# Keeping both parts of the first-layer expert weights in a DRAM scratch and fetching them per tile

### Which function is being tuned?

```python
x = x + gnn(layernorm(x), edge_index, node_vec, ...)   # node degrees, four features, two small layers
# the expert layer, on the new x
xn = layernorm(x) * gamma + beta
logits = xn @ Wr + br
top_vals, top_idx = jax.lax.top_k(logits, 2)
w = softmax(top_vals)                                  # scattered to w_full[node, e]
for e in range(8):
    h = gelu(xn @ W1[e] + b1[e])
    y = y + (h @ W2[e] + b2[e]) * w_full[..., e, None]
out = x + y
```

### Which lines change?

Ahead of everything, each expert's first-layer weights are now brought to a staging buffer, split (the high part by ScalarE, the low part by GpSimd, into the `w1cur` buffers) and stored to a DRAM scratch `w1_parts`, 1 MB per expert. In the expert stage ScalarE issues one DMA per tile, two tiles ahead, that fetches both parts (128 rows of 8 KB). The copy on ScalarE and the subtractions on VectorE and GpSimd are gone from the tile loop, and so is the fence that went with GpSimd's subtraction. Layer 1 waits for the DMA.

```diff
-        w1r = sb("w1r", [P, E * EW], F32)
+        w1_parts = nc.dram_tensor("w1_parts", (E * P, 2 * EW), F32).ap()
+        w1_stage = sb("w1_stage", [P, 2, EW], F32)
...
+                    sp.wait_ge(S["w1_low"], 2 * i + b - 1)
+                    sp.dma_start(w1_parts[bass.ds((2 * i + b - 2) * P, P), :],
+                                 w1cur[:, b, :, :].rearrange("p q n -> p (q n)").bitcast(F32)).then_inc(w1_stored[b], 16)
+                    sp.dma_start(w1_stage[:, b, :].rearrange("p (k h) -> p k h", k=KD),
+                                 w1_dram[bass.ds(2 * i + b, 1)].rearrange("a p k h -> p (a k) h")).then_inc(stage_w1[b], 16)
...
+                    pool.wait_ge(S["w1_high"], e + 1)
+                    pool.tensor_tensor(w1cur[:, b, 1, :], w1_stage[:, b, :], w1cur[:, b, 0, :].bitcast(F32), ALU.subtract).then_inc(S["w1_low"], 1)
...
-            low_weights(0, 0, 1)
-            low_weights(1, 1, 2)
-            scatter(GROUPS - 2, 0, 4)
-            low_weights(2, 0, 3)
-            low_weights(3, 1, 4)
-            scatter(GROUPS - 2, 4, GROUP)
+            scatter(GROUPS - 2)
...
             for s in range(8):
-                send_y(s, s % 4, 2 * s + 5)
-                low_weights(s + 4, s % 2, 2 * s + 6)
+                send_y(s, s % 4, s + 1)
                 if s < GROUP:
                     scatter(GROUPS - 1, s, s + 1)
             with pool.Fori(2, SLOT_TILES // 4 - 1) as i:
                 for q in range(4):
-                    send_y(4 * i + q, q, 8 * i + 2 * q + 5)
-                    low_weights(4 * i + q + 4, q % 2, 8 * i + 2 * q + 6)
+                    send_y(4 * i + q, q, 4 * i + q + 1)
...
-            with act.Fori(0, E // 2) as i:
+            def high_parts(i, b):
+                act.wait_ge(stage_w2[b], 16 * i + 16)
+                act.copy(w2h[:, bass.ds((2 * i + b) * EW, EW)], stage[b]).then_inc(S["w2_high"], 1)
+                act.wait_ge(stage_w1[b], 16 * i + 16)
+                if later(i, 1):
+                    act.wait_ge(w1_stored[b], 16 * i)
+                act.copy(w1cur[:, b, 0, :], w1_stage[:, b, :]).then_inc(S["w1_high"], 1)
...
-            def high_weights(s, b, e):
+            def load_weights(s, b, e):
                 if later(s, 2):
                     act.wait_ge(S["h_ps"], KH * (s - 1))
-                act.copy(w1cur[:, b, 0, :], w1r[:, bass.ds(e * EW, EW)]).then_inc(S["wcur_high"], 1)
+                act.dma_start(w1cur[:, b, :, :].rearrange("p q n -> p (q n)").bitcast(F32),
+                              w1_parts[bass.ds(e * P, P), :]).then_inc(w1cur_in[b], 16)
...
                 gelu(s, b, 3)
+                if to_come > 2:
+                    e = act.value_load(slot_ei[0:1, bass.ds(s + 2, 1)], min_val=0, max_val=E - 1)
+                    load_weights(s + 2, b, e)
                 if to_come > 1 and later(s, 1):
                     tanh(s + 1, 1 - b)
                 if later(s, 2):
                     scale_y(s - 2, (q - 2) % 4)
-                if to_come > 2:
-                    e = act.value_load(slot_ei[0:1, bass.ds(s + 2, 1)], min_val=0, max_val=E - 1)
-                    high_weights(s + 2, b, e)
...
-            def low_weights(s, b, e):
+            def first_bias(s, b, e):
 
                 if later(s, 2):
                     dve.wait_ge(S["h_ready"], KH * (s - 1))
-                dve.tensor_copy(b1cur[:, b, :], b1t[:, bass.ds(e * KH, KH)])
-                dve.wait_ge(S["wcur_high"], s + 1)
-                dve.tensor_tensor(w1cur[:, b, 1, 0:H], w1r[:, bass.ds(e * EW, H)], w1cur[:, b, 0, 0:H].bitcast(F32),
-                                  ALU.subtract).then_inc(S["wcur_low0"], 1)
+                dve.tensor_copy(b1cur[:, b, :], b1t[:, bass.ds(e * KH, KH)]).then_inc(S["b1_ready"], 1)
...
-            def layer1(s, b):
+            def layer1(s, b, next_in):
                 pe.wait_ge(S["xt_ready"], s + 1)
-                pe.wait_ge(S["wcur_low0"], s + 1)
-                pe.wait_ge(S["wcur_low1"], s + 1)
+                pe.wait_ge(w1cur_in[b], next_in - 16 * b)
```

More of the change, by code:

```diff
@@ L36 @@
     dst_in small_in gnn_in zeroed numbers consts prep_done spare_sent bias_moved rows_zeroed
-    beta_bc_ready w1_in b1_in b2_in mix_ps mix_copied mix_split mix_placed wrg_ready
-    w2_high w2_low onehot onehot_used degree sqrt_in sqrt_out feats_ready feat_kept
+    beta_bc_ready b1_in b2_in mix_ps mix_copied mix_split mix_placed wrg_ready
+    w1_high w1_low w2_high w2_low onehot onehot_used degree sqrt_in sqrt_out feats_ready feat_kept
     pool_step dve_step
@@ L41 @@
     u_ready ut_ps ut_ready logit_ps logits_read mask_ready pos_ps dest_ready fill_ready early_table late_table
-    pads_sent wcur_high wcur_low0 wcur_low1
+    pads_sent
     xt_ps xn_ready xth_ready xt_ready lead_step lead_ready tanh_ready weight_ready h_ps h_ready hth_first hth_second htl_ready
-    y_ps yb_ready y_ready y_sent carried
+    b1_ready y_ps yb_ready y_ready y_sent carried
 """.split()
@@ L246, in gnn_ffn_kernel @@
         stage_w2 = [sem(f"s_stage_w2_{b}") for b in range(2)]
+        stage_w1 = [sem(f"s_stage_w1_{b}") for b in range(2)]
         xg_in = [sem(f"s_xg_in{r}") for r in range(2)]
+        w1cur_in = [sem(f"s_w1cur_in{r}") for r in range(2)]
+        w1_stored = [sem(f"s_w1_stored{r}") for r in range(2)]
         block = ctx.enter_context(nc.Block())
         w2_dram = w2.rearrange("e (k p) d -> e p k d", p=P)
+        w1_dram = w1.rearrange("e (k p) h -> e p k h", p=P)
         def node_parts(dram, first, count):
@@ L287, in _ @@
             sp.dma_start(gb[:, 1, :], beta.rearrange("(k p) -> p k", p=P)).then_inc(S["small_in"], 16)
-            for k in range(KD):
-                sp.dma_start(w1r[:, :].rearrange("p (e k h) -> p e k h", e=E, k=KD)[:, :, k, :],
-                             w1[:, k * P:(k + 1) * P, :].rearrange("e p h -> p e h")).then_inc(S["w1_in"], 16)
             for b in range(2):
                 sp.dma_start(stage[b].rearrange("p (k d) -> p k d", k=KH), w2_dram[b]).then_inc(stage_w2[b], 16)
+                sp.dma_start(w1_stage[:, b, :].rearrange("p (k h) -> p k h", k=KD), w1_dram[b]).then_inc(stage_w1[b], 16)
             sp.dma_start(wr_raw, wr.rearrange("(k p) e -> p k e", p=P)).then_inc(S["gnn_in"], 16)
@@ L331, in _ @@
                                  w2_dram[bass.ds(2 * i + b, 1)].rearrange("a p k d -> p (a k) d")).then_inc(stage_w2[b], 16)
+                    sp.wait_ge(S["w1_low"], 2 * i + b - 1)
[3 more added lines that the diff above has]
+                                 w1_dram[bass.ds(2 * i + b, 1)].rearrange("a p k h -> p (a k) h")).then_inc(stage_w1[b], 16)
+            for b in range(2):
+                sp.wait_ge(S["w1_low"], E - 1 + b)
+                sp.dma_start(w1_parts[(E - 2 + b) * P:(E - 1 + b) * P, :],
+                             w1cur[:, b, :, :].rearrange("p q n -> p (q n)").bitcast(F32)).then_inc(w1_stored[b], 16)
             sp.wait_ge(S["mix_split"], 1)
@@ L539, in _ @@
                 for q in range(4):
-                    send_y(4 * i + q, q, 8 * i + 2 * q + 5)
-                    low_weights(4 * i + q + 4, q % 2, 8 * i + 2 * q + 6)
+                    send_y(4 * i + q, q, 4 * i + q + 1)
             for q in range(4):
-                send_y(SLOT_TILES - 4 + q, q, 2 * SLOT_TILES - 3 + q)
+                send_y(SLOT_TILES - 4 + q, q, SLOT_TILES - 3 + q)
         @block.scalar
         def _(act):
-            with act.Fori(0, E // 2) as i:
+            def high_parts(i, b):
[5 more added lines that the diff above has]
+                act.copy(w1cur[:, b, 0, :], w1_stage[:, b, :]).then_inc(S["w1_high"], 1)
+            for b in range(2):
+                high_parts(0, b)
+            with act.Fori(1, E // 2) as i:
                 for b in range(2):
-                    act.wait_ge(stage_w2[b], 16 * i + 16)
-                    act.copy(w2h[:, bass.ds((2 * i + b) * EW, EW)], stage[b]).then_inc(S["w2_high"], 1)
+                    high_parts(i, b)
             act.wait_ge(S["small_in"], 32)
@@ L605, in tanh @@
                 act.activation(half_tanh[:, b, :], lead[:, b, 1, :], ACT.Tanh, scale=0.5).then_inc(S["tanh_ready"], 1)
-            def high_weights(s, b, e):
+            def load_weights(s, b, e):
                 if later(s, 2):
                     act.wait_ge(S["h_ps"], KH * (s - 1))
-                act.copy(w1cur[:, b, 0, :], w1r[:, bass.ds(e * EW, EW)]).then_inc(S["wcur_high"], 1)
+                act.dma_start(w1cur[:, b, :, :].rearrange("p q n -> p (q n)").bitcast(F32),
+                              w1_parts[bass.ds(e * P, P), :]).then_inc(w1cur_in[b], 16)
             def gelu(s, b, m):
                 act.wait_ge(S["h_ps"], KH * s + m // 2 * 2 + 2)
+                if m == 0:
+                    act.wait_ge(S["b1_ready"], s + 1)
                 if later(s, 2):
@@ L645, in expert_step @@
                     scale_y(s - 2, (q - 2) % 4)
-                if to_come > 2:
```

(16 more changed lines are left out.)

### What does the profiler show before the change?

How to read it: one execution, slowest core, us unless ns; L and a number is a source line. 1 busy time by engine, 2 the same in 40 slices (tenths; PEclk the granted TensorE clock), 3 DMA queues, 4 the chain that set the end, 5 groups by cost and what they waited for, 6 DMA issues and landing times. The chain is left out here.

```text
span 736.1 us, 16008 instructions
## 1 busy us (share of the span) xinstructions
PE 621.8 (84%) x4415; PEld 587.0 (80%) x4416; DVE 550.7 (75%) x1190; ACT 358.8 (49%) x791; POOL 429.6 (58%) x437
## 2 busy tenths in 40 slices
PE   4999999976999984688887999899889889899980
PEld 4999999973778763678787988799889889888870
DVE  6786655532687777398887888998899899899960
ACT  0132000001665564456665677667767676666740
POOL 3256500000057777888886677677677767676763
PEclk9999999999999985689999999999999999999995
DMA  8721000008237744545544344344434444343432
GB/s 287 172 77 54 1 0 0 0 0 243 79 120 234 231 152 137 196 124 123 131 81 75 60 84 83 61 80 66 83 60 84 73 71 79 64 81 63 86 37 35
DMA packets 58791, 69.27 MB, mean 94 GB/s; under 512 B 13074, under 2 KB 45019, under 8 KB 58636
## 3 DMA queue, kind: packets, MB, share of 16 engines
q0 software_dynamic: 21344, 27.65, 21.4%
q1 hardware_dynamic: 37420, 41.31, 19.2%
HBM read 32.05 MB, written 36.87 MB: 94 GB/s over the span
## 5 line engine op out<-in xcount | busy, mean ns | idle before, releaser
L508 POOL DMA_INDIRECT out_dram<-arena,y_row x112 | 186.0, 1661 | 35.7 <-issue 34.6
L488 POOL DMA_INDIRECT routed<-arena,dest x98 | 98.5, 1005 | 149.9 <-DVE dest L796 121.6
L1116 PE MATMUL bank<-xth,w1cur 128*128 128x256 f32 x448 | 135.7, 303 | 59.0 <-DVE xtl L908 46.3
L616 ACT ACTIVATE hbuf<-bank,b1cur 128x256 f32<-128x256 f32 x224 | 99.5, 471 | 137.5 <-PE bank L1118 137.5
L1007 PE MATMUL bank<-arena 125*98 125x64 bf16 x800 | 147.1, 363 | 4.6 <-DVE arena L696 4.6
L1007 PEld LDWEIGHTS bank<-arena 125*98 125x98 bf16 x800 | 146.8, 281 | 4.7 <-DVE arena L696 4.7
L1116 PEld LDWEIGHTS bank<-xth,w1cur 128*128 128x128 f32 x448 | 89.4, 199 | 69.8 <-issue 68.0
L1132 PE MATMUL bank<-w2h,hth 128*128 x448 | 130.7, 292 | 2.0 <-DVE htl L919 2.0
L1117 PE MATMUL bank<-xtl,w1cur 128*128 128x256 f32 x448 | 130.5, 291 | 0.0
L1118 PE MATMUL bank<-xth,w1cur 128*128 128x256 f32 x448 | 130.3, 291 | 0.0
L1133 PE MATMUL bank<-w2l,hth 128*128 x448 | 126.3, 282 | 0.0
(11 more groups left out here) (174 smaller groups left out, 1002.8 us busy)
## 6 DMA issues: line engine op xcount, KB each, us to landing
xg<-routed SPq DMA_DIRECT2D x56, 259.0 KB, 3.1
arena<-in_x_dram SPq DMA_DIRECT2D x6, 896.0 KB, 7.4
w1r<-in_L_ffn_W_dram SPq DMA_DIRECT2D x2, 2048.0 KB, 12.9
hbuf<-in_L_ffn_W_dram SPq DMA_DIRECT2D x8, 512.0 KB, 6.4
out_dram<-arena SPq DMA_DIRECT2D x7, 512.0 KB, 3.2
routed<-pad_rows SPq DMA_DIRECT2D x9, 259.0 KB, 4.0
out_dram<-arena SPq DMA_DIRECT2D x6, 384.0 KB, 2.6
out_dram<-arena,y_row POOLq DMA_INDIRECT x112, 4.0
```

Source lines behind the costliest of these rows:

```text
L488: pool.indirect_dma_start(out=routed[:, :], out_offset=bass.IndirectOffsetOnAxis(dest[0:rows, g % RINGS, k, j:j + 1], 0), in_=ring[g % RIN ...
L508: pool.indirect_dma_start(out=out[:, :], out_offset=bass.IndirectOffsetOnAxis(y_row[:, q, h:h + 1], 0), in_=ybuf[:, q % 2, h, :], in_offse ...
L616: act.activation(hbuf[:, b, m, :], bank[2 + 2 * b + m // 2][:, (m % 2) * TILE:(m % 2 + 1) * TILE], ACT.Gelu, bias=b1cur[:, b, m:m + 1]).th ...
L1116: pe.matmul(o, w1cur[:, b, 0, cols], xth[:, b, k, :], start=(k == 0), stop=False)
```

### How long did it take before?

| what | value |
|---|---|
| time, median of 3 (lowest, highest) | 738.77 us (738.15, 742.01) |
| span of the profiled execution | 736.1 us |
| busy share of the span: PE, DVE, ACT, POOL | 84%, 75%, 49%, 58% |
| from 440 to 640 us, 28 tiles: ACT copy of the weights (L610) | 28 x 1037 ns |
| the same stretch: low half on DVE (L899), on POOL (L517) | 27 x 953 ns, 28 x 1879 ns |
| the same stretch: indirect store (L508), fence (L498) on POOL | 56 x 1653 ns, 56 x 574 ns |
| the same stretch: indirect store, issue to landing | 4.1 us |
| the same stretch: load of a tile's rows (L364), issue to landing | 259 KB, 3.2 us |

### Faster or slower?

Slower: a run takes 8.4% more time than it did.

The changed kernel took 808.43 us (median; 796.79 to 811.62) where the kernel before took 739.63 us beside it: a ratio of 1.084, with a 95% interval of 1.076 to 1.092. The profiled execution, at 811.62 us, is the slowest of those timed, with a span of 809.8 us; the three others lie 2 to 15 us under it, so only differences well above that are read from its trace alone.

The account below looks back on a forecast made before the run. GpSimd's chain of stores was taken as the bound, its landings delayed by the fetch: 10 to 35 us more, 1 or 2 for the start, about 5 back, given as about 14 us more. Forecast 752 us, between 716 and 790.

Parts of the forecast that it names:

- That the chain of stores would be the bound: Expert stage: GpSimd's store chain takes 6.8 us per tile whatever the vector work; the step can fall only 0.35 us.
- How much the DMA engines would be filled: Expert stage: fetch 3.1 us of all sixteen engines, present traffic 3.1 us, together 6.2 us of a 7 us step.
- How much later a store would land: Expert stage: second store lands 0.5 to 1 us later, step 7.3 to 7.8 us, 10 to 35 us more.
- The cost of the split at the start: Start, ahead of everything: the longer split of the weights costs 1 or 2 us.
- The smaller gain: Last group: its shorter scatters give back about 5 us.
- The prediction's other case: Expert stage: fetch falls mostly between store landings, step 6.8 us, time about 718 us; faster was given 0.33.

### Why was the prediction wrong?

**The main cause.** The change made the kernel slower, 808.4 us where it was 739.6, mainly because the 1 MB fetched per tile delays the stores of the tile's results, and GpSimd starts the stores of one tile only when those of the tile before have landed. Of the 73.7 us between the two profiled executions the expert stage, where this happens, has 57.7, the start 12.7 and the end 3.3. The mean time from the second store's start to the fence behind it rose from 4.4 to 5.8 us. Behind it come 0.19 us of fence, 0.46 us to the first store, and 1.56 + 0.30 us to the next second store: 2.5 us, so 8.3 us per tile in all, and 8.4 us were measured where it had been 7.2. With 128 KB fetched in place of 1 MB, and all else as in the changed kernel, the time was 721.6 us. With the full 1 MB and the stores of two tiles allowed in flight (to scratch rows, so that nothing has to be kept in order) it was 731.5 us; with the same scratch rows and the old order it was 798.3 us. The loss takes both: the bytes, and a chain that waits for a landing once per tile.

**That the chain of stores would be the bound: right.** The prediction held that GpSimd's chain of stores would not let a step fall under 6.8 us, so that the work taken off VectorE and GpSimd could give little. With an eighth of the fetch the landing was 4.1 us, the step 6.6 us, just under that floor as landing and fence were a little shorter, and the gain 2.4%. The vector work did go: VectorE's busy share fell from 92% to 52%, and its subtraction of h from 2.19 to 0.68 us.

**How much the DMA engines would be filled: right.** The prediction reckoned 3.1 us of all sixteen engines for a fetch. The fetch's queue was busy for 36.1% of 200 us with 23.8 tiles, 3.0 us each. Queue figures of the kernel after from 440 to 640 us (packets, MB, share of 16 engines):

```profile
q10 hardware_dynamic: 3437, 25.01, 36.1%
q0 software_dynamic: 6995, 6.38, 25.1%
q1 hardware_dynamic: 3582, 6.60, 11.6%
```

**How much later a store would land: the step that failed.** The prediction took 0.5 to 1 us for a store that shares the engines with the fetch, and so 10 to 35 us over the stage; the expert stage grew by 57.7 us. A store whose fetch was issued from 2.0 us before to 1.6 us after the store's start took 7.4 us, 3.0 us more, which is about the whole fetch of 3.0 us. In one such step, in 2.5 us the fetch had 89% of the engines' time and the stores 9%: by its size such a store waits for nearly all of the fetch, where the prediction had the two share. The other stores took 4.4 us, as before. With 16 of 36 in the bad case the mean is 1.4 us more. The prediction treated the overlap as a mild average; it had to ask at what point of the chain the fetch is issued. That the point decides is shown by moving only the issue, behind the scaling of the results: 25 of 33 fetches then met a second store, and the time rose to 841.9 us.

The Trainium skill, DMA: Bandwidth & Descriptors, section "Issuing engines are not separate DMA queues", says that DMAs begun by the scalar, sync or gpsimd engine run on the same 16 engines and interleave, whoever began them. The trace agrees: ScalarE's fetch and GpSimd's stores are on queues of their own (q10 and q0), and the store still takes 7.4 us instead of 4.4. The Trainium skill, DMA: Bandwidth & Descriptors, section "Queues, rings and completion order", says that each engine drains a whole packet of one queue's descriptors before it turns to another queue. No run here shows where such a turn begins and ends, only that both queues move packets in the same stretch, 106 of the fetch and 41 of the stores in 2.5 us. That the ratio stayed at 1.084 with the fetch cut into rows of 2 KB instead of 8 KB shows only that the length of a row doesn't set the delay.

**How a late landing reaches TensorE: not foreseen.** VectorE may fill the row numbers of a tile only when the stores of the tile four before have landed. With GpSimd's chain behind, VectorE stood at this copy for 64.6 us of 200, and TensorE then for 36.3 us for the low part of x. Part of the loss is also TensorE's clock: the granted clock from 540 to 640 us was 0.90, with falls to 0.85 and 0.72 behind stretches in which TensorE had waited, and TensorE was busy for 6.9 us per tile (163.7 us for 23.8 tiles) instead of 6.4. With shorter waits it came back, to 1.00 with an eighth of the fetch and to 0.93 and then 0.98 with two tiles' stores in flight. How much of the loss the clock makes by itself was not separated.

**The cost of the split at the start: also mis-sized.** The prediction took 1 to 2 us for the longer split of the weights ahead of everything, and the graph layer began 16.0 us later. The split adds eight GpSimd subtractions of 128x1024 and spreads them over the time in which VectorE makes the comparisons that feed TensorE's counting. Both timelines of the kernel after, from 12 to 20 us:

```profile
12.70 2.81 POOL L452 TENSOR_TENSOR w1cur<-w_stage,w1cur 128x1024 fp32r<-128x1024 f32 x1
```

```profile
13.21 3.14 DVE L703 TENSOR_TENSOR arena<-arena 125x1568 bf16<-125x1568 bf16 x1
16.27 2.82 DVE L705 TENSOR_TENSOR arena<-arena 125x1024 bf16<-125x1024 bf16 x1
```

Beside a GpSimd subtraction each comparison takes about 3 us. Alone they take 0.98 and 0.69 us, as in the kernel before:

```profile
9.11 0.98 DVE L694 TENSOR_TENSOR arena<-arena 125x1568 bf16<-125x1568 bf16 x1
10.00 0.69 DVE L696 TENSOR_TENSOR arena<-arena 125x1024 bf16<-125x1024 bf16 x1
```

The kernel before also had comparisons of 2.7 to 3.2 us beside its eight second-layer subtractions, but there TensorE waited only 4.6 us for comparisons. With twice as many subtractions it waited 18.8 us. With the first-layer subtraction cut to one column, and every load, copy and store of the split kept, the graph layer began at 173.85 us and the time was 786.2 us; by the ratios that is 15 us less than the changed kernel. The Trainium skill, SBUF — State Buffer, section "Who interferes with whom", says that a VectorE instruction with two SBUF inputs contends with a GpSimd instruction that reads SBUF, as its second input comes through a shared read interface. The trace agrees, with 3.14 us for a comparison of 0.98 us.

**The smaller gain, and the sum.** The prediction took 5 us back for the shorter scatters of the last group. Between the start of the graph layer and the first tile 3.3 us of the 16.0 came back; no run separates what gave them. The prediction's terms at their middles also add up to some 19 us and not to the 14 that it gave (22.5 for the stage, 1.5 for the start, 5 back). That slip is small beside what was missed: the forecast of 752 us lies 56 us under the measured time.

**What the other side was worth.** The prediction's other case, a fetch that falls between the landings so that the time is 718 us, didn't come by itself: the issue of the fetch drifts against the stores, and 16 of 36 met. The range, 716 to 790 us, ended 18 us under the measured time. The expert stage went 23 us beyond the most that was forecast for it, and the start, up to the first tile, 11 us.

### What carries over to other kernels?

Before moving work from engines to DMA, look for waits on a landing that occur once per step, above all a chain in which one tile's stores wait for those of the last: there a big transfer that is issued on top of the store costs about its own full length (here 3 us in the mean), even with the engines on average only 73% busy. Price it by the point at which it is issued and not by the mean load, and loosen the chain first (here worth 67 us of 798, measured with results that went to scratch rows; whether `out` would still be summed rightly with two tiles in flight was not tested). Work moved to a start stage is free only if the engines that it runs beside don't slow: GpSimd subtractions stretched VectorE's comparisons three- to fourfold and cost 14.7 us.

### What did the runs show of the hardware that was not expected?

- A store of 128 rows of 1 KB took 7.4 us from its start to the fence behind it instead of 4.4 when a fetch of 1 MB was issued by another engine from 2.0 us before to 1.6 us after it. It was hardly touched, at 4.1 us, in most cases (eight of ten) when the fetch was issued 2 us after the store's start. The packets of the fetch began 2 us after its issue, as those of the store do, and while they ran the fetch had 89% of the engines' time. Why single stores took up to 9.6 us was not tested.
- Rows of 2 KB instead of 8 KB in the fetch made no difference, 801.0 against 798.3 to 808.4 us for kernels with 8 KB rows and the same order of stores.
- With the stores of two tiles in flight the 16 DMA engines were 88% busy from 540 to 640 us, at 228 GB/s, and the step was still only 6.8 us.
